# Attention scores in fp32 on two row halves of the array, maxima in quarters, three score banks

## The diff under test

Keys and queries are kept twice: rounded to fp16 (for the maxima) and in fp32 (for the scores). A score is one fp32 product of 64 contracted rows for each half of the heads, one on the upper and one on the lower row half of the array, and a rank-one fp16 product adds the shift. Three banks take the scores in turn. The row halves run one unit apart: the lower half of unit u stands beside the upper half of unit u + 1. Maxima are taken in quarters of the keys (about 400), one for each row half in a pair, in three banks. Keys are turned by fp32 products with the identity, in four groups inside the units of the batch (TURN_U). The low parts, and the DMA copies that placed keys and queries on the other partitions, are gone. GpSimd takes the rotation products of batches 2 and 3 ahead of the sums, and nine sums of a batch in place of eight.

```diff
+KEY_PARTS = ((0, 401), (401, 801), (801, 1201), (1201, 1601))
+TURN_U = (16, 19, 22, 24)
...
-POOL_ADDS = 8
+POOL_ADDS = 9
...
-                        last = pe.transpose(dst[:, at:at + P], k_split[n][:, t, :, :].rearrange("p a d -> p (a d)"), ident16[:, :])
+                    for e in range(2):
+                        last = pe.matmul(dst[both_rows(e), at:at + P], kv[n][:, t, :], ident[:, :], start=True, stop=True)
...
+                for r in range(2):
+                    pe.matmul(bank[M0 + (2 * j + r) % 3][:, 0:end - first], q_hi[both_rows(r), pair, n, :, :].rearrange("p a s -> p (a s)"),
+                              k_high[n % 2][both_rows(r), first:end], start=True, stop=True).then_inc(max_ready, 1)
...
+            def score_exact(b, u, e):
+
+                t, part = unit(b, u)
+                pe.matmul(score_bank(b, u)[0:rows(t), e, :], k_exact[b][both_rows(e), P * t:P * t + rows(t)],
+                          q_exact[both_rows(e), FILLS // 2 * part:FILLS // 2 * part + FILLS // 2, b, :, :].rearrange("p g a s -> p (g a s)"), start=True, stop=False)
+
+            def score_shift(b, u, e):
+
+                t, part = unit(b, u)
+                return pe.matmul(score_bank(b, u)[0:rows(t), e, :], ones16[DC * e:DC * e + 1, 0:rows(t)], shifts[DC * e:DC * e + 1, b % 2, unit_cols(part)], start=False, stop=True)
...
+                if u > 0:
+
+                    pe.wait_ge(half_scored, UNITS * b + u + 1)
+                if UNITS * b + u >= 2:
 
                     pe.wait_ge(exp_done, UNITS * b + u - 1)
...
+                if u > 0:
+                    score_exact(b, u, 1)
+                if u + 1 < UNITS:
+                    score_exact(b, u + 1, 0)
+                elif b + 1 < B:
+                    score_exact(b + 1, 0, 0)
...
+                score_shift(b, u, 1).then_inc(score_ready, 1)
+                if u + 1 < UNITS:
+                    score_shift(b, u + 1, 0).then_inc(half_scored, 1)
```

More of the change, by code:

```diff
@@ L38 @@
 QT = QC // P
-KEY_HALVES = ((0, 801), (801, 1601))
+KEY_PARTS = ((0, 401), (401, 801), (801, 1201), (1201, 1601))
+PARTS = len(KEY_PARTS)
+GROUP = 4
+GROUPS = -(-KT // GROUP)
 RING = 7
@@ L43 @@
 BANK = 512
[L46 to L49, removed]
+VALUES_U = {4: (0,), 6: (1,), 8: (2,), 10: (3,), 12: (4,), 14: (5,), 16: (6,), 18: (7,), 20: (8,), 22: (9,), 24: (10,), 25: (11,)}
+LAST_VALUES_U = 1
+HOLD_U = 2
+SUMS_U = 7
 OUT_U = 23
 SHIFT_U = 24
-KEY_HIGH_U = 21
+TURN_U = (16, 19, 22, 24)
 LAST_BATCH_U, LAST_HOLD_U = 1, (2, 15)
@@ L123, in unit, with unit_cols @@
     return divmod(u, 2) if b < B - 1 else (u % KT, u // KT)
[L126 to L131, removed]
+def unit_cols(part):
+    return slice(QC // 4 * part, QC // 4 * part + QC // 4)
 def held_cols(n):
@@ L153, in last_adds, with max_slot @@
     return ADDS * half + max(t, 1)
[L156 to L162, removed]
+def max_slot(n, j):
+    return divmod(j, PARTS) if n == 0 else (j % (QT // 2), j // (QT // 2))
 class Steps:
@@ L341, in bass_perceiver_two_layers @@
         keys = Region(nc, ctx, "keys", 2 * B * LP // 2)
[L342 to L345, removed]
+        k_exact = [keys.cut(LP) for _ in range(B)]
         keys.reset()
@@ L350, in bass_perceiver_two_layers @@
         xs = [[hidden[t][:, 4 * c:4 * c + 4, :].rearrange("p c t -> p (c t)").rearrange("p (h s) -> p h s", h=HPC) for c in range(2)] for t in range(GT)]
-        q_both = sb("q_both", [P, HH, B, 2, S], F16)
-        q_shift = sb("q_shift", [P, HH, B, 2, S], F16)
+        q_exact = sb("q_exact", [P, FILLS, B, 2, S])
+        rolling = Region(nc, ctx, "rolling", LP + QC // 2)
+        k_high = [rolling.cut(LP, dt=F16) for _ in range(2)]
+        shifts = rolling.cut(2, QC // 2, dt=F16)
+        rolling.reset()
         q_hi = sb("q_hi", [P, FILLS, B, 2, S], F16)
-        wide_k = [[q[:, 0:FILLS, :, :, :].rearrange("p g b a s -> p (g b a s)").bitcast(F32).rearrange("p (b h s) -> p b h s", b=2, h=HPC) for q in (q_both, q_shift)], wide_late]
+        wide_k = [[q_exact[:, 0:FILLS // 2, :, :, :].rearrange("p g b a s -> p (g b a s)").rearrange("p (b h s) -> p b h s", b=2, h=HPC), rolling.cut(2, HPC, S)], wide_late]
         lows = Region(nc, ctx, "lows", B * HH * S // 2)
-        q_lo = lows.cut(FILLS, B * 2 * S, dt=F16).rearrange("p g (b a s) -> p g b a s", b=B, a=2)
-        lows.reset()
         y_first = lows.cut(GT, D)
@@ L400, in bass_perceiver_two_layers @@
         bank += [s_bank[0][:, :], s_bank[1][:, :], v_bank[:, :], w_bank[:, :]]
-        M0, M1, S0, S1, V, W = 0, 2, 4, 5, 6, 7
+        M0, M1, M2, SX, S0, S1, V, W = range(8)
         x_in = sem("x_in")
@@ L536, in cross_out, with vals_bank, mixed_bank @@
             return bank[S0][:, 0:D] if n == B else w_bank[:, D * (n > 1):D * (n > 1) + D]
+        def vals_bank(s, t):
+            return TILE_BANKS[t][0 if (s, t) == (0, 0) else 3][:, 0:D]
+        def mixed_bank(s, t):
+            return TILE_BANKS[t][2 if (s, t) == (0, 0) else 3][:, 0:D]
         def hidden_bank(t, q):
@@ L562, in to_query_of, with key_group, copied, score_bank @@
             return to_query[:, :, 2 * n:2 * n + 2, :, :].rearrange("p c a e d -> p c (a e d)")
-        def key_tiles(n):
-            return [(bank[KEY_BANKS[n][0]].bitcast(F16), range(0, KEY_SPLIT)), (bank[KEY_BANKS[n][1]].bitcast(F16), range(KEY_SPLIT, KT))]
+        def key_group(j):
+            return slice(GROUP * P * j, min(L, GROUP * P * (j + 1)))
+        def copied(engine, n, j):
+            engine.wait_ge(high_copied, GROUPS * n + j + 1)
+            engine.wait_ge(exact_copied, GROUPS * n + j + 1)
+        def score_bank(b, u):
+            return bank[SX + (UNITS * b + u) % 3].rearrange("p (e c) -> p e c", e=2)
+        def rope_products(engine, n):
+            engine.wait_ge(raw_in[n], 16 * 2)
+            if n > 0:
+                engine.wait_ge(rope_done, n)
+            engine.tensor_tensor(products.rearrange("p t k (d r) -> p t k d r", r=2), raw[n].unsqueeze(2).broadcast_to([P, KT, 2, DC]).rearrange("p t k (d r) -> p t k d r", r=2),
+                                 turns.unsqueeze(4).broadcast_to([P, KT, 2, DC // 2, 2]), ALU.mult).then_inc(products_made, 1)
         def rope_sum(engine, n):
@@ L628, in _ @@
             load_keys(3)
[L630 to L642, removed]
             sp.wait_ge(job_ready, JOBS)
@@ L646, in _ @@
                 sp.dma_start(own[name][tuple(slice(None) for _ in own[name].shape)], a[name]).then_inc(own_in, 16)
-            sp.wait_ge(query_placed, 16 * 12)
             sp.dma_start(ctx_first[0:DC], a["ctx_first"]).then_inc(first_in, 16)
             sp.dma_start(x_wo, a["x_wo"]).then_inc(late_in, 16)
[L651 to L662, removed]
+            sp.wait_ge(score_ready, UNITS)
+            sp.dma_start(pair_v, a["pair_v"]).then_inc(pair_v_in, 16)
+            sp.wait_ge(rope_done, B)
+            for name, dst in LATE.items():
+                if name != "x_wo":
+                    sp.dma_start(dst, a[name]).then_inc(late_in, 16)
             for t in range(GT):
@@ L734, in _ @@
             pool.wait_ge(rest_made, 1)
-            for b in range(B):
-                last = pool.memset(k_one[b][DC:DC + 1, 0:L], 1.0)
-            last.then_inc(rest_made, 1)
+            pool.memset(ones16[:, :], 1.0).then_inc(rest_made, 1)
             pool.wait_ge(rest_made, 2)
             rope_sum(pool, 1)
-            key_lows(pool, 1)
+            for n in range(2, B):
+                rope_products(pool, n)
+                rope_sum(pool, n)
             for b in range(B - 1):
@@ L775, in copy_to_query, with copy_high, copy_exact @@
                 act.activation(to_query_of(n), bank[JOB_BANK[TO_QUERY + n]].rearrange("p (c m) -> p c m", c=2), ACT.Copy).then_inc(to_query_copied, 1)
[L777 to L783, removed]
+            def copy_high(n, j):
+                act.wait_ge(keys_turned, GROUPS * n + j + 1)
+                at = key_group(j)
+                act.activation(k_high[n % 2][:, at], bank[KEY_BANKS[n][j]][:, 0:at.stop - at.start], ACT.Copy).then_inc(high_copied, 1)
+            def copy_exact(n, j):
+                act.wait_ge(keys_turned, GROUPS * n + j + 1)
+                at = key_group(j)
+                act.activation(k_exact[n][:, at], bank[KEY_BANKS[n][j]][:, 0:at.stop - at.start], ACT.Copy).then_inc(exact_copied, 1)
             def query_copy(n):
@@ L793, in shift_copy @@
                 act.wait_ge(shift_ready, n + 1)
-                if n == 0:
-                    act.wait_ge(query_placed, 16 * 12)
-                act.activation(q_shift[DC:DC + 1, :, n, :, :].rearrange("p g a s -> p g (a s)"), m_bank[1][DC:DC + 1, :].rearrange("p (g c) -> p g c", c=2 * S), ACT.Copy).then_inc(shift_copied, 1)
+                act.activation(shifts[0:DC + 1, n % 2, :], bank[M2][0:DC + 1, :], ACT.Copy).then_inc(shift_copied, 1)
             def hold(n):
@@ L823, in exps @@
                             act.wait_ge(sum_added[batch % 2], ADDS * (batch // 2) + last_adds(2 * last + 1))
[L824 to L827, removed]
```

(197 more changed lines are left out.)

76 lines of the change are left out of this document (24 added, 52 removed).

## The computation

```python
kv_rope = kv_c * cos[None] + _rotate_half(kv_c) * sin[None]
...
scores = jnp.einsum('bhsr,bhlr->bhsl', q_r, k_r)
attn = jax.nn.softmax(scores, axis=-1)
ctx_c = jnp.einsum('bhsl,bld->bhsd', attn, kv_rope)
```

## The kernel as it stood

| | |
|---|---|
| median of 3 runs | 267.27 us (267.01 to 287.35) |
| profiled execution, slowest core | 267.51 us, span 265.7 us |
| TensorE busy | 244.7 us (92%) |
| VectorE / ScalarE / GpSimd busy | 166.7 / 124.3 / 101.5 us |
| first exponential of batch 0 | at 55.5 us |
| granted clock, mean of a core | 0.961 to 0.994 |

### Profiler output for the unedited kernel

How to read it: one execution, slowest core, us unless ns; L and a number is a source line. 1 busy time by engine, 2 the same in 40 slices (tenths; PEclk the granted TensorE clock), 3 DMA queues, 4 the chain that set the end, 5 groups by cost and what they waited for, 6 DMA issues and landing times.

```text
span 265.7 us, 4286 instructions; the slowest of 8 cores (260.5 to 265.7 us)
## 1 busy us (share of the span) xinstructions
PE 244.7 (92%) x1683; PEld 139.4 (52%) x1683; DVE 166.7 (63%) x264; ACT 124.3 (47%) x246; POOL 101.5 (38%) x67
## 2 busy tenths in 40 slices
PE   6579999999998999989999999999998799879995
PEld 2467654544443444434444655655786397454553
DVE  0107688866659979686796476968754535464354
ACT  1014452475448735676345485554543364351431
POOL 9000202029992699817999620000006003201423
PEclk9999999999999999999999999999999999997999
DMA  6999699687000100007980000000000000000001
GB/s 166 215 308 285 209 311 263 136 286 248 0 4 0 33 0 0 2 0 232 314 302 2 0 0 4 0 2 1 0 2 0 0 2 0 0 2 0 0 1 39
DMA packets 8379, 22.40 MB, mean 84 GB/s; under 512 B 2384, under 2 KB 3928, under 8 KB 7720
## 3 DMA queue, kind: packets, MB, share of 16 engines
q1 hardware_dynamic: 8360, 22.14, 28.4%
HBM read 19.48 MB, written 0.26 MB: 74 GB/s over the span
## 4 chain that ended last, share of the span: by engine, by line
PE 73%; POOL 8%; ACT 5%; DMA 5%; DVE 4%; issue 3%; SPq 1%; POOLq 0%; ACTq 0%; DVEq 0%
PE v_bank L1494 9%; PE s_bank L1473 7%; POOL shared L693 7%; PE s_bank L1479 6%; DMA shared<-in_qk 5%; PE v_bank L1508 4%; PE m_bank L1443 4%; PE m_bank L1760 3%; PE m_bank L1446 2%; PE w_bank L1539 2%; PE m_bank L1365 1%; PE m_bank L1664 1%; PE m_bank L1351 1%; PE w_bank L1528 1%; PE w_bank L1388 1%
## 5 line engine op out<-in xcount | busy, mean ns | idle before, releaser
L1030 DVE TENSOR_REDUCE maxes<-m_bank 128x1 f32<-128x801 f32 (+1 forms) x64 | 61.8, 987 | 25.2 <-PE m_bank L1443 21.7
L693 POOL TENSOR_TENSOR shared<-shared 128x1024 f32<-128x1024 f32 x24 | 57.1, 2379 | 33.2 <-ACT shared L825 30.3
L825 ACT ACTIVATE shared<-s_bank 128x512 f32<-128x512 f32 (+1 forms) x78 | 45.2, 597 | 40.0 <-PE s_bank L1479 39.8
L1473 PE MATMUL s_bank<-q_both,keys 128*64 128x512 f16 (+1 forms) x200 | 40.3, 384 | 3.2 <-ACT shared L825 2.7
L1494 PE MATMUL v_bank<-shared,kv_area 128*64 128x512 f32 (+1 forms) x156 | 40.1, 593 | 0.0
L1479 PE MATMUL s_bank<-q_shift,keys 65*64 65x512 f16 (+1 forms) x200 | 39.9, 381 | 0.0
L706 POOL TENSOR_TENSOR x_res<-x_res,turned_area 128x256 f32<-128x256 f32 x4 | 3.8, 951 | 82.0 <-DVE queries_area L204 82.0
L1473 PEld LDWEIGHTS s_bank<-q_both,keys 128*64 128x64 f16 (+1 forms) x200 | 11.6, 109 | 27.2 <-issue 11.8
L1443 PE MATMUL m_bank<-keys,q_both 128*64 128x512 f16 x192 | 24.4, 334 | 0.0
L1082 DVE TENSOR_TENSOR shared<-shared 128x512 f32<-128x512 f32 (+1 forms) x24 | 16.5, 689 | 6.6 <-ACT shared L827 5.6
L1479 PEld LDWEIGHTS s_bank<-q_shift,keys 65*64 65x64 f16 (+1 forms) x200 | 11.7, 109 | 13.8 <-issue 11.4
(11 more groups left out here) (307 smaller groups left out, 389.4 us busy)
## 6 DMA issues: line engine op xcount, KB each, us to landing
wo<-in_wo SPq DMA_DIRECT2D x2, 2048.0 KB, 10.1
shared<-in_qk SPq DMA_DIRECT2D x4, 576.0 KB, 9.9
shared<-in_wq SPq DMA_DIRECT2D x4, 512.0 KB, 14.8
rope<-in_w SPq DMA_DIRECT2D x2, 1024.0 KB, 10.4
rope<-in_experts SPq DMA_DIRECT2D x1, 2048.0 KB, 17.0
rope<-in_ctx SPq DMA_DIRECT2D x4, 384.0 KB
q_both<-q_hi SPq DMA_DIRECT2D x8, 128.0 KB, 6.7
keys<-keys SPq DMA_DIRECT2D x4, 200.1 KB, 2.7
```

Source lines behind the costliest of these rows:

```text
L693: pool.tensor_tensor(sums[b % 2][:, :, :], before[:, :, :], probs[k % RING][:, :, :], ALU.add).then_inc(sum_added[b % 2], 1)
L825: act.activation(probs[k % RING][0:rows(t), half, :], s_bank[u % 2][0:rows(t), :], ACT.Exp).then_inc(exp_done, 1)
L1030: dve.tensor_reduce(maxes[:, g, part:part + 1], m_bank[k][:, 0:end - first], AX.X, ALU.max).then_inc(max_taken, 1)
L1473: pe.matmul(part, k_both[b][:, keys_at], unit_queries(q_both, b, u), start=True, stop=False)
```

## A guess before measuring

TensorE was taken to bound the score phase. Units +11, maxima -11, turned keys +8 and closed gaps -4 us gave +4 us; with 5 us for changes of shape, the forecast was 276 us, range 258 to 294.

## Measured

New time over old: 1.252, so slower.

The kernel became slower: 333.94 us against 267.14 us, a ratio of 1.252 (95% interval 1.243 to 1.260). The profiled execution took 334.88 us, its slowest core (core 5) 333.1 us.

The account below looks back on a forecast made before the run.

Parts of the forecast that it names:

- the price of a unit: Score loop on TensorE: fp32 pair 0.43 to 0.48 us plus shift 0.11 us, about +0.11 us for 104 units, +11 us.
- TensorE sets the pace of the loop: Score phase: the second batch's chain runs almost only through TensorE's rows, which fill some 30 of about 32 us.
- values on column halves pay 0.15 us behind scores on row halves: Loop: 0.15 us per change of shape, twice for some 60 groups of values, up to 18 us, counted as 5 us.
- The maxima, forecast at half of 0.34 us: Blocks of maxima on TensorE: they halve, -0.17 us for 64 slots, -11 us.
- closing the gaps at the batch ends: Batch ends: keys turned inside the batch close two gaps of about 2 us, -4 us.
- keys turned in fp32: Turning keys for four batches: some 2.8 us in place of 0.85 us, +8 us.
- VectorE has slack in the loop: Loop: VectorE, like ScalarE, GpSimd and the dropped DMA copies, has slack and gives little; no size named.
- The strongest case to the other side: Changes of shape cost nothing in the stream, third score bank and earlier keys remove start-up waits: near 258 us.
- the time would pass 300 us if the row halves did not overlap: Score pairs on TensorE: without overlap of the two row halves, the kernel would pass 300 us.

## Afterwards

### Why the prediction failed

Forecast were 276 us, range 258 to 294, slower the likeliest; the time was 333.94 us.

The main cause: in the score loop TensorE needs 0.84 us for the products of one unit, where it needed 0.43 us. Over 104 units that is 43 us, out of 57.7 us on a core at full clock. The step that failed is the price of a unit: 0.43 to 0.48 us for the fp32 pair and 0.11 us for the shift, +0.11 us a unit, +11 us. The overlap of the row halves that it supposed is real (starts 0.01 us apart). What it left out is that the shift's product, one row, is another shape of the array than the 64-row score. With 64 rows in the shift's product, columns and waits unchanged, the second fp32 pass fell from 0.31 to 0.21 us and the shift, where maxima on row halves follow it, from 0.22 to 0.11 us. The kernel took 310.55 us in place of 333.94, and a core at full clock in the loop 306.5 us in place of 319.2. So of the 0.41 us that a unit grew, 0.2 us are changes of shape around the shift, 0.11 us its own columns, and about 0.1 us the first fp32 pass, which takes 0.3 us where an fp32 pass needs 0.21. Padding the shift takes away both halves of the 0.2 us ahead of maxima (48 units) and one half ahead of products on column halves, where the shape changes all the same. The last 0.1 us is read from the traces and wasn't taken apart: the load of this pass's weights isn't covered by the products before it, behind values it starts with the pass (both at 142.61 us on core 5 after the change), and behind maxima, with 64 rows in the shift's product, it waits for TensorE's own previous shift product.

The Trainium skill, TensorEngine Tiling (Array Packing), Key Properties, says that a change of the tiling mode, other than a change of tile, drains TensorE, and that different tiles can load weights and multiply in parallel. This case's traces agree with both: 0.10 to 0.15 us a change, and pairs that start 0.01 us apart.

Point by point:

- That TensorE sets the pace of the loop was right: after, the chain still runs through its rows, and the other engines' busy time hardly moved.
- That values on column halves pay 0.15 us behind scores on row halves was right: 1.01 us in place of 0.86 for the values behind scores in batches 0 to 2. The row it rests on, 1.01 us at 115.12 us before the change, stands between the products of the last, short tile and the keys turned on the whole array, so it does show a change of shape. For 5 us forecast, values and sums took 6.8 us more in the loop of core 6. But the rule was applied to the values alone. The maxima, forecast at half of 0.34 us, took 0.18 us from start to start where a unit follows them (26 of the 48 blocks in the loop of core 6) and 0.27 to 0.28 us where values, sums or turned keys follow, because a change of shape stands behind them as well: 5.9 us less in the loop, where the forecast's price gives 8.2. With only the maxima put on row halves in the kernel before, a block rose from 0.34 to 0.44 us and what followed from 0.86 to 1.01 us.
- That closing the gaps at the batch ends would give back 4 us was too much. The gaps were read from the chain; TensorE itself was idle for 1.16 us in each of the two (core 6 before). These waits are gone, and a new one of 0.37 us came in batches 1 and 2, where VectorE's reciprocal delays the reductions. That leaves about 1.6 us.
- That keys turned in fp32 cost 8 us more was about right on core 6: 4.2 us more in the chain of the set-up and 4.9 us more in the loop.
- That VectorE has slack in the loop was nearly right, by the two waits of 0.37 us. In the set-up, which the forecast left out but for the keys, the first score starts 7.6 us later: the chain has the 4.2 us for the turned keys there, and VectorE's reductions and copies between the blocks of maxima. How the 7.6 us divide was not tried.
- That the granted clock would stay was supposed without a word. After, core 5 had a mean clock of 0.89 and 0.88 in two windows of the loop and took 333.1 us, core 6 with full clock there 319.2 us. So about 14 us of the measured time are the clock on the slowest core.
- The strongest case to the other side, changes of shape that cost nothing, is refuted. The remark that the time would pass 300 us if the row halves did not overlap had the size without the reason.

Not settled: what the kernel would take without TensorE's wait for its own shift product, and why the clock fell on some cores and not on others.

### What to carry to other kernels

Price a product on part of the array by what stands before and after it: here a change of shape (rows contracted, row or column halves) cost 0.10 to 0.15 us, as much as the 256 columns of a small product. Rank-one terms deserve the shape of their neighbours, padded with zero rows: it cost no columns and saved 0.1 us a unit, or 0.2 us where the product behind has the same shape too, 12.7 us in all on a core at full clock. When products are regrouped to save such changes, look at who drains the banks, for a denser stretch of small blocks runs into the reducing engine, as two tiles of values in a row did (1.87 us as hoped, 3 us slower in all).

### What the runs showed of the hardware that was not expected

- A product of one contracted row is a shape of its own beside one of 64 rows on the same row half: 0.2 us a unit between the two forms of the shift, with maxima of 64 rows behind it. The load of its weights, 0.09 us in both forms, starts with its product in the one-row form and 0.21 us ahead of it, under the fp32 pass, in the 64-row form.
- The granted clock of a core fell to half within the loop in runs with many changes of shape: after the change as made, core 5 had 0.89 from 106 to 152 us with TensorE shown busy for 45.24 of 46 us, and with the 64-row shift the same core had 1.00 in that window, 44.95 us busy. But it doesn't follow the changes of shape alone: core 6 kept the full clock with the one-row shift, and with the 64-row shift and paired values, fewer changes still, core 2 had 0.83 from 120 to 130 us. It is an observation on a few executions, not a cause shown. The busy share doesn't tell the two apart.
